# Gated linear attention on eight cores: state decay, residual sum and the two widest score levels move from VectorE to ScalarE and TensorE

**Trace summary.** One profiled execution on the slowest core, in us unless ns is written; L12 is line 12 of the kernel. 1 busy time (PEld: TensorE's weight loads), 2 busy tenths in 40 slices (PEclk: granted clock), 3 DMA queues, 4 the chain that ended last, 5 costly groups with the idle time before them and its releaser, 6 DMA issues. The chain is left out here.

```text
span 609.9 us, 8931 instructions; the slowest of 8 cores (601.3 to 609.9 us)
## 1 busy us (share of the span) xinstructions
PE 506.7 (83%) x2898; PEld 333.0 (55%) x2898; DVE 427.0 (70%) x1041; ACT 239.7 (39%) x521; POOL 263.4 (43%) x397
## 2 busy tenths in 40 slices
PE   4566977897895788999889769999999986889976
PEld 3456967787773455655545534443444324556653
DVE  2779899888665589866417678798678622779861
ACT  3434224422114211223656615556566773111210
POOL 3678778877553275775623100000000112556540
PEclk9877678767769789999989889999999999989987
DMA  8900000000001100000000000000000000000000
GB/s 218 257 21 1 1 2 0 2 1 1 2 0 35 35 1 0 2 0 0 2 0 1 1 3 2 3 2 2 2 0 2 3 1 1 1 9 10 17 17 18
DMA packets 8116, 10.28 MB, mean 17 GB/s; under 512 B 963, under 2 KB 7622, under 8 KB 8006
## 3 DMA queue, kind: packets, MB, share of 16 engines
q1 hardware_dynamic: 8070, 9.71, 6.2%
HBM read 8.59 MB, written 1.05 MB: 16 GB/s over the span
## 5 line engine op out<-in xcount | busy, mean ns | idle before, releaser
L1987 DVE TENSOR_REDUCE att_maxes<-att_MX 128x1 f32<-128x512 f32 (+3 forms) x192 | 93.6, 549 | 21.6 <-PE att_MX L2124 15.1
L2099 ACT ACTIVATE att_PT<-att_ST 128x512 f32<-128x512 f32 (+3 forms) x192 | 83.2, 492 | 37.7 <-PE att_ST L2157 26.4
L2121 PE MATMUL att_MX<-att_KT,att_QT 128*128 128x512 bf16 (+3 forms) x192 | 60.9, 337 | 7.2 <-DVE att_maxes L1987 3.3
L2154 PE MATMUL att_ST<-att_QT,att_KT 128*128 128x512 bf16 (+3 forms) x192 | 60.6, 328 | 2.8 <-ACT att_PT L2099 2.3
L1535 PE MATMUL gla_score_ps<-gla_qq,gla_kk 128*128 128x64 f32 x224 | 52.4, 366 | 9.8 <-POOL gla_ks L1250 7.5
L2062 POOL TENSOR_TENSOR x_all<-x_all,att_w_bo 128x256 f32<-128x256 f32 x8 | 5.8, 726 | 122.8 <-DVE x_all L2022 122.7
L1535 PEld LDWEIGHTS gla_score_ps<-gla_qq,gla_kk 128*128 128x128 f32 x224 | 50.0, 275 | 14.4 <-issue 9.1
L705 PE MATMUL ffn_shared_ps<-wdT,ffn_hqT 128*128 128x256 f32 x192 | 53.1, 422 | 1.9 <-ACT ffn_hqT L562 1.9
L705 PEld LDWEIGHTS ffn_shared_ps<-wdT,ffn_hqT 128*128 128x128 f32 x192 | 37.4, 208 | 20.1 <-issue 10.2
L601 PE MATMUL ffn_gate_ps<-wgT,ffn_xqT 128*128 128x352 f32 x128 | 45.8, 505 | 0.9 <-ACT ffn_xqT L568 0.9
L156 POOL TENSOR_TENSOR ffn_h<-ffn_h,ffn_hmagic 128x704 f32<-128x704 f32 x16 | 26.8, 1675 | 43.7 <-DVE ffn_hmagic L149 43.7
(11 more groups left out here) (224 smaller groups left out, 1225.2 us busy)
## 6 DMA issues: line engine op xcount, KB each, us to landing
att_KT<-const_fills SPq DMA_DIRECT2D x1, 1024.0 KB, 13.3
att_QT<-const_fills SPq DMA_DIRECT2D x1, 1024.0 KB, 6.9
out<-x_all SPq DMA_DIRECT2D x8, 128.0 KB, 1.7
x_all<-x SPq DMA_DIRECT2D x1, 768.0 KB, 10.3
att_QT<-L_ffn_w_down SPq DMA_DIRECT2D x1, 704.0 KB, 10.8
att_QT<-L_ffn_w_gate SPq DMA_DIRECT2D x1, 640.0 KB, 7.4
att_QT<-L_ffn_w_up SPq DMA_DIRECT2D x1, 640.0 KB, 8.6
gla_mask<-const_level_masks SPq DMA_DIRECT2D x1, 448.0 KB, 10.2
```

Of the source, the lines that this page charges most:

```text
L1987: VE.tensor_reduce(maxes[:, ph, hh, i % HALF_TILES, half:half + 1], MX[:, u % UNIT_RING, 0:unit_keys(i, half)[0]], AX.X, ALU.max).then_inc ...
L2099: A(PT[:, m % 2, hh, cs:QHALF], ST[:, (GROUP * m + hh) % SCORE_RING, cs:QHALF], ACT.Exp, scale=SCALE_B).then_inc(done["exp"], 1)
L2121: last = mm(MX[:, u % UNIT_RING, 0:keys], QT[:, PHASES[ph][0], h, at:at + P], KT[:, h, k_first:k_first + keys], start=True, stop=not masked)
L2154: last = mm(ST[:, n % SCORE_RING, cs:QHALF], KT[:, h, kt * P:(kt + 1) * P], QT[:, qh, h, cs:QHALF], start=True, stop=not diag)
```

**Timings so far.**

| what | value |
|---|---|
| median of three runs | 612.15 us |
| profiled execution | 611.68 us, span of its slowest core 609.9 us |
| busy share of the span | TensorE 83%, VectorE 70%, ScalarE 39%, GpSimd 43% |
| first stage from 84 to 108 us, busy | TensorE 19.74, VectorE 22.29, ScalarE 8.97, GpSimd 19.94 of 24 us |
| mean granted TensorE clock, 84 to 108 us | 0.71 of full speed |
| the same two records of score products of one head (L1535) | 0.67 us at 104.33, 0.41 us at 115.37 |

**Reference program.**

```python
q = silu(x @ wq); k = sigmoid(x @ wk); v = x @ wv; f = 1 - k
theta = cumsum(sign(f - 0.5), axis=1) * PI           # two heads of 128 features
qr = concat([q * cos(theta), q * sin(theta)]); kr = concat([k * cos(theta), k * sin(theta)])
# for each token t, S is 256 x 128 for each head:
S = S * exp(gt)[..., None] + kt[..., None] * vt[..., None, :]      # exp(gt) = f
o = einsum('bhk,bhkv->bhv', qt * scale, S)
out = layernorm_without_bias(o * sigmoid(x @ wg1 @ wg2)) * norm_w
x = x + out @ wo
```

**Modification.** All of it is in the first stage. VectorE no longer decays the state: ScalarE multiplies the old state by the chunk's decay into `faded`, TensorE adds that to the state sums by a product with the identity, and ScalarE copies the sums back to `state` and `state_s`. The residual is added by a product of the identity with `x` inside the output projection, and ScalarE copies the sum to `x`. Levels 5 and 6 are no longer taken with a mask by VectorE: TensorE computes only their valid blocks, at the partitions that they have in `att`, and ScalarE copies them there. The running sum takes its start from the last column of the chunk before and no longer from a copy. The buffer of decay products is guarded by the events of its readers instead of that of the finished state. TensorE's state sums stand behind the scores of level 1 and no longer ahead of them.

```diff
@@ -740,6 +740,7 @@
 NL = len(LEVELS)
 
 LATE = 4
+DIRECT = (5, 6)
 MADE = 8
 
 DEEP = 3
@@ -847,6 +848,7 @@
         oT = sb("oT", [P, DEEP, KD, P])
         state = sb("state", [P, BATCH, HEADS_A, P])
         state_s = sb("state_s", [P, BATCH, HEADS_A, P], BF16)
+        faded = sb("faded", [P, 2, HEADS_A, P])
         turns = sb("turns", [P, BATCH, HEADS_A])
         ones = sb("ones", [P, P])
         minus_one = sb("minus_one", [P, 1])
@@ -894,6 +896,13 @@
 
             return score_ps[:, int(i >= LATE), 0:H2 // 2].rearrange("p (h n) -> p h n", h=HEADS_A)
 
+        def direct_blocks(i):
+
+            L = LEVELS[i]
+            at = (LEVELS[i] - LEVELS[DIRECT[0]]) * HEADS_A
+            bank = score_ps[:, 1, at:at + HEADS_A * L].rearrange("p (h n) -> p h n", h=HEADS_A)
+            return [(first, bank[first:first + L, :, :]) for first in range(0, P, 2 * L)]
+
         def halves(ap, L):
 
             return ap.rearrange("p (b a l) -> p b a l", a=2, l=L)
@@ -961,20 +970,20 @@
                 if j == 0:
                     dve.wait_ge(done["made"], MADE)
                 if j >= 1:
-                    dve.wait_ge(done["turns"], j)
+                    dve.wait_ge(done["turn"], j)
                 for hd in range(HEADS_A):
+                    before = turn[:, (p - 1) % DEEP, hd, P - 1:P] if j >= 1 else turns[:, j % BATCH, hd:hd + 1]
                     last = V.tensor_tensor_scan(turn[:, p, hd, :], sign[:, j % 2, hd * P:(hd + 1) * P],
-                                                ones[:, :], turns[:, j % BATCH, hd:hd + 1], ALU.add,
-                                                ALU.mult)
+                                                ones[:, :], before, ALU.add, ALU.mult)
                 last.then_inc(done["turn"], 1)
 
             def decays(j, p):
 
-                dve.wait_ge(done["turn"], j + 1)
-                V.tensor_copy(turns[:, j % BATCH, :], turn[:, p, :, P - 1]).then_inc(done["turns"], 1)
                 dve.wait_ge(done["flip"], j + 1)
                 if j >= DEEP:
-                    dve.wait_ge(done["state"], j - DEEP + 1)
+                    dve.wait_ge(done["k_turned"], j - DEEP + 1)
+                if j > DEEP:
+                    dve.wait_ge(done["faded"], j - DEEP)
                 V.tensor_tensor(products(p, 0), flip[:, p, :], f[:, p, :], ALU.mult).then_inc(done["decay"], 1)
 
             def deltas(j, p, n):
@@ -1041,21 +1050,6 @@
                 V.bn_stats(ostats[:, p, :], o[:, p, :]).then_inc(done["ostats"], 1)
                 dve.wait_ge(done["ostats"], j + 1)
                 V.bn_aggr(omv[:, p, :], ostats[:, p, :]).then_inc(done["omoments"], 1)
-
-            def next_state(j, p):
-
-                dve.wait_ge(done["state_sums"], j + 1)
-                for s, kept in ((0, state), (1, state_s)):
-                    for hd in range(HEADS_A):
-                        last = V.scalar_tensor_tensor(
-                            kept[:, j % BATCH, hd, :], kept[:, j % BATCH, hd, :],
-                            products(p, NL)[:, hd:hd + 1], u_ps[:, s, hd, :], ALU.mult, ALU.add)
-                last.then_inc(done["state"], 1)
-
-            def add_output(j):
-
-                dve.wait_ge(done["out"], j + 1)
-                V.tensor_tensor(x[:, j, :], x[:, j, :], out_ps, ALU.add).then_inc(done["x"], 1)
 
             def weights_largest(n):
 
@@ -1142,8 +1136,6 @@
                 if nxt:
                     query(t + 1, p_next)
                 weights(t, 0)
-                if there(t - 3):
-                    add_output(t - 3)
                 if now:
                     take_diagonal(t, p)
                 weights(t, 1)
@@ -1168,10 +1160,7 @@
                 next_front(t, 2, 3)
                 if late:
                     query_level(t - 1, p_late, 6)
-                    take_level(t - 1, p_late, 5)
                 weights(t, 5)
-                if last and hands_on(t - 2):
-                    next_state(t - 2, p_last)
                 next_front(t, 4, 5)
                 if nxt:
                     decays(t + 1, p_next)
@@ -1182,7 +1171,6 @@
                     deltas(t + 1, p_next, 0)
                 if late:
                     query_level(t - 1, p_late, 7)
-                    take_level(t - 1, p_late, 6)
                 next_front(t, 6)
                 if t > tiles:
                     front.x_rows.rescale(dve, t - tiles - 1)
@@ -1201,7 +1189,6 @@
             for hd in range(HEADS_A):
                 V.tensor_copy(eye2[:, hd, :], ident[:, :]).then_inc(done["eye"], 1)
             in_slots(slot, -2, tiles + 2, DEEP)
-            add_output(tiles - 1)
             dve.wait_ge(loads["masks"], 2 * 16)
             for n, name in enumerate(("mask_q", "mask_k")):
                 V.tensor_copy(attention["w"][name][:], loads["score_masks"][:, n, :])
@@ -1447,6 +1434,36 @@
                     last = A(oT[:, p, k, :], oT_ps[:, k, :], ACT.Copy, scale=w["norm"][:, k:k + 1])
                 last.then_inc(done["oT"], 1)
 
+            def output_added(j):
+
+                act.wait_ge(done["out"], j + 1)
+                A(x[:, j, :], out_ps, ACT.Copy).then_inc(done["x"], 1)
+
+            def fade_state(j, p):
+
+                act.wait_ge(done["prod%d" % NL], j + 1)
+                act.wait_ge(done["state"], j)
+                for s, kept in ((0, state), (1, state_s)):
+                    for hd in range(HEADS_A):
+                        last = A(faded[:, s, hd, :], kept[:, 0, hd, :], ACT.Copy,
+                                 scale=products(p, NL)[:, hd:hd + 1])
+                last.then_inc(done["faded"], 1)
+
+            def next_state(j):
+
+                act.wait_ge(done["state_sums"], j + 1)
+                act.wait_ge(done["o_sum"], j + 1)
+                A(state[:, 0, :, :], u_ps[:, 0, :, :], ACT.Copy)
+                A(state_s[:, 0, :, :], u_ps[:, 1, :, :], ACT.Copy).then_inc(done["state"], 1)
+
+            def take_direct(j, p, i):
+
+                L = LEVELS[i]
+                act.wait_ge(done["scores%d" % i], j + 1)
+                for first, bank in direct_blocks(i):
+                    last = A(att[first:first + L, p, :, first + L:first + 2 * L], bank, ACT.Copy)
+                last.then_inc(done["att%d" % i], 1)
+
             def weights_out(n):
 
                 act.wait_ge(done["w_turned"], n + 1)
@@ -1460,12 +1477,16 @@
                 late, p_late = there(t - 1), (p - 1) % DEEP
                 last, p_last = there(t - 2), (p - 2) % DEEP
                 before, after = TURN_GROUPS.get(t, ([], []))
+                if there(t - 3):
+                    output_added(t - 3)
                 if t == FIRST_TURN_SLOT + 2:
                     for n in before:
                         weights_out(n)
                 if nxt:
                     gates(t + 1, p_next)
                     angles(t + 1, p_next)
+                if late:
+                    take_direct(t - 1, p_late, 5)
                 if there(t + 2):
                     normalise(t + 2, (p + 2) % DEEP)
                 if nxt:
@@ -1474,12 +1495,18 @@
                     normed_out(t + 2, (p + 2) % DEEP)
                 if nxt:
                     output_gate(t + 1, p_next)
+                if late:
+                    take_direct(t - 1, p_late, 6)
                 if last:
                     normalise_output(t - 2, p_last)
+                if last and hands_on(t - 2):
+                    next_state(t - 2)
                 for n in PIECES.get(t, ()):
                     weights_roundings(n)
                 if last:
                     output_out(t - 2, p_last)
+                if late and t - 1 >= 1 and hands_on(t - 1):
+                    fade_state(t - 1, p_late)
                 if late and hands_on(t - 1):
                     keys_out(t - 1, p_late)
                 if t != FIRST_TURN_SLOT + 2:
@@ -1489,6 +1516,7 @@
                     weights_out(n)
 
             in_slots(slot, -2, tiles + 2, DEEP)
+            output_added(tiles - 1)
 
         @block.tensor
         def _(pe):
@@ -1529,6 +1557,15 @@
                     pe.wait_ge(done["att_diag" if i == 0 else "att%d" % (i - 1)], j + 1)
                 pe.wait_ge(done["qs%d" % i], j + 1)
                 pe.wait_ge(done["ks%d" % i], j + 1)
+                if i in DIRECT:
+                    for first, bank in direct_blocks(i):
+                        for hd in range(HEADS_A):
+                            k = slice(hd * P + first, hd * P + first + L)
+                            q = slice(k.stop, k.stop + L)
+                            mm(bank[:, hd, :], kk[:, p, k], qq[:, p, q], start=True, stop=False)
+                            last = mm(bank[:, hd, :], ks[:, p, k], qs[:, p, q], start=False, stop=True)
+                    last.then_inc(done["scores%d" % i], 1)
+                    return
                 for hd in range(HEADS_A):
                     s = slice(hd * P, (hd + 1) * P)
                     out = level_ps(i)[:, hd, :].rearrange("p (b l) -> p b l", l=L)
```

(18 more changed lines are left out.)

**Predicted.** TensorE was taken to set most of each first-stage slot: 1.8 us added, 1.5 us hidden, net 0.3 us in eight slots, 2 us on 612, gave 614 us. The range was 597 to 626 us.

**After the run.** The kernel needs nearly the same time, 0.26% more.

The changed kernel takes 612.98 us against 612.15 us (medians); the ratio is 1.0026 with a 95% interval of 1.0015 to 1.0037, so it is 1.6 us slower, and clear of the noise. The ratios leave out executions in which one half of the chip ran at a lower clock than the other, the medians of times do not, so that a ratio can differ from that of two times. On the slowest core, nearly 18 us more of ScalarE's work (257.3 against 239.7 us) and 10 us less of VectorE's (416.7 against 427.0) changed almost nothing in the time.

What follows compares the result with a forecast made beforehand.

Steps and rivals of the forecast that it cites:

- the net 0.3 us a slot: First stage: TensorE's gain of 1.8 us per slot less 1.5 us hidden, in each of eight slots, 2 us in all.
- VectorE's work in the middle of the slot lies under TensorE's: First-stage slots: VectorE is about as full as TensorE, but its mid-slot work, including the state updates, is covered by TensorE's.
- the rest of VectorE's relief: Per first-stage slot, beside four state updates: two takes of 0.33 us each and a residual sum of 0.41 us go.
- TensorE stands still for 3 us ahead of a slot until VectorE takes the last early score level: Slot start at 102.49 us: TensorE had idled 2.98 us until VectorE took the last early score level.
- be hidden in the gap: First-stage slots: 1.5 us of TensorE's added work per slot hidden in its gap and by VectorE's relief.
- TensorE gains 1.4 to 2.2 us per slot: First stage: four full-precision 128x128 products plus one 128x256 product lengthen TensorE's work per slot, 1.8 us in the middle.
- the pair of records that takes 0.74 us: TensorE's state products, from which about 0.4 us per added 128x128 product at the lower clock was read.
- 0.9 to 1.7: Us per first-stage slot for TensorE's four added 128x128 products, from the higher to the lower clock.
- The residual product's 0.5 us: First-stage output projection: one added 128x256 product on TensorE, half of the projection's 1.13 us.
- The way to the other side: VectorE 2.4 us lighter closes most of the 2.98 us gap, TensorE's clock stays higher: 596 us; over 2% faster, chance 0.22.

**Why the prediction was right, and where its reasons were not.**

The prediction was 614 us with a range of 597 to 626; the time is 612.98 us, 0.26% slower by the ratio, so value and direction were right. The reasons were right in part, and that the value came within about 1 us is in part luck: the net 0.3 us a slot that was forecast stands for differences of up to 9 us that cancel.

The main cause of the result is that the parts of the change cancel in the first stage. From the second diagonal to the first product of the second stage the median core took 156.6 us before, 149.4 us with the direct levels 5 and 6 alone, 150.2 us with the residual product as well, and 159.3 us with the state part too, which is the whole change; what lies behind took 408.6 us instead of 410.8. Each is one profiled execution, in which cores with one program differ by up to 11 us. Why the state part costs 9.1 us there is not shown: its four products lengthen TensorE's state sums from 1.32 to 3.13 us in a slot, but the same products on the kernel before, with zeros, made this stretch 3.2 us shorter (153.4 us).

Why so little of what was moved shows: VectorE's state updates were not on the path, and the work put on TensorE at the end of a slot fell into idle time that GpSimd holds open. With the four state updates left out of the kernel before and nothing added, the time was 612.28 us (ratio 0.9996, 0.9980 to 1.0013), the first stage took 156.5 us instead of 156.6, and VectorE waited 2.26 us for TensorE's scores of level 6. At the end of a slot GpSimd makes two passes of 1.7 and 1.6 us over a piece of the weights of the next stage, a VectorE product that falls into the second takes 1.61 us instead of 0.52, and TensorE idles until it is done. From the query projections to the next diagonal a slot takes 7.67 us before and 7.54 us after, though TensorE's share grew by 0.8 us; with the passes cut from 640 columns to 16 it takes 5.68 and 6.48 us, and the 0.8 us appears. The kernel before meets the pass in most slots and not in all (5.5 to 8.4 us, 7.33 on the mean of 40, against 7.38 after). The cut alone makes its first stage 11.2 us shorter (145.4 against 156.6 us), more than any part of the change did.

Point by point:

- That VectorE's work in the middle of the slot lies under TensorE's: right for the time as far as the state updates go, as the run without them shows; the rest of VectorE's relief was not tried alone. A reservation is that the median core became 2.7 us faster in it (605.3 against 608.0 us).
- That TensorE stands still for 3 us ahead of a slot until VectorE takes the last early score level: the row was right, and the reading of it wrong. The step that failed is taking the engine that the row names for the cause. VectorE's chain was held up by GpSimd's pass; with the passes cut the gap is 1.10 us in both kernels, as it is on core 0 of the kernel before in the one slot in which VectorE's product began ahead of the pass. What the prediction let "be hidden in the gap" is hidden there, 0.8 us a slot, but behind GpSimd.
- That TensorE gains 1.4 to 2.2 us per slot, as a sum of products at known durations: that is not a price. The same four products on the kernel before, with zeros, made it faster, 609.01 us (0.9957), as TensorE's clock in the slots went from 0.72 to 0.80. A product's 0.43 us at the lower clock is no price while it also changes which stretches run at the lower clock. The sum was also off by itself: the pair of records that takes 0.74 us is one product and not two, the four products add 1.81 us to a slot at the lower clock where 0.9 to 1.7 was allowed, and they stand in six slots and not in eight. The residual product's 0.5 us was right (0.59 us). The direct levels were in no term of TensorE's sum, and they relieve it: level 5's eight block products take 0.64 us (105.94 to 106.58 us) where the four whole ones took 1.24 us (108.25 to 109.49 us).
- The way to the other side, that the gap mostly closes and the clock stays longer at its higher level: it happened in one place. Ahead of the last diagonal the gap fell from between 1.8 and 2.2 us to 1.1 us, the end of the stage ran at 0.97 instead of 0.74 and took 35.4 instead of 38.6 us on core 1, and 2.4 us came back behind the stage. In the slots ahead of that one, where the gap stayed at 2.15 us, the clock was at its lower level for about half of the time (0.76 of full speed against 0.72 before in five slots, 0.72 against 0.79 in the sixth), and they took 4.1 and 2.3 us more. On core 1 these balance to 4.1 + 2.3 - 3.2 - 2.4 = 0.8 us, where the ratio of the times gives 1.6 us; what lies ahead of the second diagonal was 1.3 us shorter on this core.

What the prediction had no word for is that the time is that of the slowest core, and that cores doing the same work take different courses of the clock. With the direct levels alone the cores took 596.5 to 610.3 us in one execution; the median core gained 7 us (601.0 against 608.0) and the slowest none (610.1 against 610.0). The state and residual parts together took the median core back to 608.8 us. In the first stage it is the state part that costs it (150.2 us without, 159.3 with it); for the whole time that is not settled, since undoing the state part alone gave 608.5 us for the median core, but with later stages longer on several cores.

The rule of the Trainium skill that bears on the held-up product is in "SBUF — State Buffer", section "Who interferes with whom": a VectorE instruction with two inputs in SBUF and a GpSimd instruction that reads SBUF use a shared port, and the one that starts first keeps it for its whole duration. The trace agrees: in the kernel before, the VectorE product that began at 140.56 us, 0.13 us into GpSimd's pass, ended at 142.17 us, 0.14 us after the pass.

**What to carry to other kernels.**

When a wait names an engine, look at what that engine was doing then: an instruction three times its usual length points to a third engine, here GpSimd, and work moved between the other two at that place shows little until that one is relieved (0.8 us a slot here). Where TensorE idles a little in each round of a loop, read its granted clock by stretch before pricing a product, since an added product can pay for itself and a removed wait can give nothing. And read all cores, not the slowest alone: a part of a change that gains 7 us on the median core can be invisible in the time.

**What the runs showed of the hardware that was not expected.**

- More TensorE work made a stage shorter: with products of zeros added to the kernel before there were 24 more records in five slots of the first stage, and they took 94.0 us at a granted clock of 0.80 instead of 101.1 us at 0.72 (core 1; 97.3 against 101.1 us in the median of eight cores).
- Cores with one program and equal work fall into different courses of the clock between its two levels, 1.2 and 2.4 GHz, and stay there for several slots: 102.9 and 94.7 us for the same five slots in one execution of the kernel with the direct levels alone.
- The gap alone does not decide it. In the changed kernel the last diagonal followed 1.1 us of idle time and the clock was 0.97 after it; in the kernel before without VectorE's state updates, core 1 had the same 1.1 us there and a clock of 0.71 (158 to 198 us).
- Eight products of 32 columns took 0.64 us where four of 64 columns took 1.24 us, half of them full-precision and half bfloat16 in both, in stretches at the lower clock.
- In a later stage some cores of one execution ran at a granted clock of 0.81 for 65 us and more while others ran at 0.97 to 1.00: cores 0, 1, 6 and 7 in one kernel, 4 and 5 in another, 2 to 5 in a third.
